# Second loop of a fused two-layer graph kernel: how the count banks are begun, Pool's pause, and ACT's first pairs

### Which function is being tuned?

```python
h = maximum(layernorm(x), 0)
x = x + attention_layer(h, edges, edge_attr)        # first loop
h = maximum(layernorm(x), 0)
h = logmap0(h) @ W.T + b
dinv = maximum(degree, 1) ** -0.5
msg = h[src] * (dinv[src] * dinv[dst])[:, None]
out = segment_sum(msg, dst)                         # second loop
x = x + expmap0(out)
```

### Which lines change?

A bank is no longer begun by a product with zeros over all of its 500 columns. The first tile whose 32-row window covers the whole bank runs first on it with `start=True`, and the tiles before it that touch the bank are taken just after it; so a bank's earlier products move later. The number of products with one-hots stays at 32 a count. The last bank and its copy shrink from 20 rows to 10. In Pool's `gather1` the wait before tile 7 for the seven gathers already issued is gone. ACT's first two pairs are written out ahead of its loop, which then starts at 1.

```diff
@@ -93,9 +93,14 @@
 
 ROW0 = [min(max(round((t + 0.5) * P * N / E - W / 2), 0), P - W) for t in range(T)]
 EB = 512 // NT
-CB = -(-(ROW0[-1] + W) // EB)
-FIRST = [min(t for t in range(T) if ROW0[t] + W > EB * k) for k in range(CB)]
-LAST = [max(t for t in range(T) if ROW0[t] < EB * (k + 1)) for k in range(CB)]
+ROWS = ROW0[-1] + W
+CB = -(-ROWS // EB)
+BANK_ROWS = [(EB * k, min(EB * (k + 1), ROWS)) for k in range(CB)]
+COVER = [min(t for t in range(T) if ROW0[t] <= e0 and ROW0[t] + W >= e1) for e0, e1 in BANK_ROWS]
+TOUCH = [[t for t in range(T) if ROW0[t] < e1 and ROW0[t] + W > e0] for e0, e1 in BANK_ROWS]
+COUNT_ORDER = [sorted([(k, t) for k in range(CB) for t in TOUCH[k] if max(t, COVER[k]) == now],
+                      key=lambda kt: (kt[0], kt[1] != COVER[kt[0]], kt[1])) for now in range(T)]
+LAST = [[t for now in COUNT_ORDER for k, t in now if k == bank][-1] for bank in range(CB)]
 ROUND = 12582912.0
 SC = H + C + 1
 TILES = GROUPS * T
@@ -274,7 +279,6 @@
         src_hi = runs(place(late, 0))
         src_key = runs(place(late, 1))
         iota_key = place(late, 2, NT * W // 2).bitcast(F16)
-        zeros_b = place(late, 4, 256)[0:1, :].bitcast(BF16)
         oh_keys = [ST[:].rearrange("p a t e -> p (a t e)").bitcast(BF16),
                    fwd_reset8[:].rearrange("p g h t -> p (g h t)").bitcast(BF16)]
 
@@ -460,6 +464,11 @@
             bank = [ps_q[0], ps_q[1], ps_s[0], ps_s[1], ps_b, ps_r, turned[1]][i // 4]
             return bank[:, i % 4 * D:(i % 4 + 1) * D]
 
+        def bank_rows(k):
+
+            w = BANK_ROWS[k][1] - BANK_ROWS[k][0]
+            return count_banks[k][:, 0:NT * w].rearrange("p (h e) -> p h e", e=w)
+
         def known(g):
 
             return isinstance(g, int)
@@ -709,8 +718,6 @@
                 if not (known(n) and n < 2):
                     wait_apart(pool, s_agg1, 2 * n - 2, (s_tab[0], 32 * 3))
                 for t in range(T):
-                    if t == HALF:
-                        wait_apart(pool, s_g1[j], 8 * T * (n - j) + 16 * t, (s_tab[0], 32 * 3))
                     pool.indirect_dma_start(out=kv[:, j, t, 0:D], out_offset=None, in_=hs_tab,
                                             in_offset=bass.IndirectOffsetOnAxis(ap=idx[:, j, t:t + 1], axis=0))\
                         .then_inc(s_g1[j], 16)
@@ -1231,7 +1238,7 @@
             for k in range(0, NT * W, P):
                 w = min(P, NT * W - k)
                 M_.mark(V.tensor_scalar(iota_key[:, k:k + w], iota[:, 0:w], float(k), None, ALU.add))
-            M_.then(V.memset(zeros_b, 0.0))
+            M_.sync()
 
 
             stats(M_, s_x2l)
@@ -1250,7 +1257,7 @@
                     square_norm(i - 1)
             square_norm(NT - 1)
             M_.sync()
-            V.memset(counts[:, :, CB * EB:P], 0.0).then_inc(s_cblank, 1)
+            V.memset(counts[:, :, ROWS:P], 0.0).then_inc(s_cblank, 1)
 
             v_, y_, t_, nc_, q_, ser, at_, a_ = [sm[:, i, :] for i in range(8)]
 
@@ -1479,8 +1486,7 @@
                     act.wait_ge(s_agg1, 2 * n - 1)
                 for k in banks:
                     act.wait_ge(s_cnt, CB * n + k + 1)
-                    A.copy(counts[:, :, EB * k:EB * (k + 1)],
-                           count_banks[k][:, 0:NT * EB].rearrange("p (h e) -> p h e", e=EB)).then_inc(s_cntc, 1)
+                    A.copy(counts[:, :, BANK_ROWS[k][0]:BANK_ROWS[k][1]], bank_rows(k)).then_inc(s_cntc, 1)
 
             with act.If_eq(in_order, 1):
                 one_hots1(0, 0)
@@ -1497,7 +1503,9 @@
                         one_hots1(n + 2, j)
                     norm_part(2 * n + 1)
 
-                with act.Fori(0, DG // 2 - 1) as m:
+                pair(0, 0)
+                pair(1, 1)
+                with act.Fori(1, DG // 2 - 1) as m:
                     pair(2 * m, 0)
                     pair(2 * m + 1, 1)
                 pair(DG - 2, 0, far=False)
@@ -1692,16 +1700,14 @@
                 for t in range(T):
                     if t % 4 == 0:
                         pe.wait_ge(s_ohr, 2 * T * n + 2 * min(t + 4, T))
-                    keys = oh_key(t).rearrange("p (h w) -> p h w", w=W)
-                    for k, bank in enumerate(count_banks):
-                        if FIRST[k] == t:
-                            M.matmul(bank[:, 0:NT * EB], zeros_b[:, 0:P], zeros_b[:, 0:NT * EB], start=True, stop=False)
-                        e0, e1 = max(ROW0[t], EB * k), min(ROW0[t] + W, EB * (k + 1))
-                        if e0 < e1:
-                            mm = M.matmul(bank[:, 0:NT * EB].rearrange("p (h e) -> p h e", e=EB)[:, :, e0 - EB * k:e1 - EB * k],
-                                          oh_node[:, t, :], keys[:, :, e0 - ROW0[t]:e1 - ROW0[t]], start=False, stop=LAST[k] == t)
-                            if LAST[k] == t:
-                                mm.then_inc(s_cnt, 1)
+                    for k, tile in COUNT_ORDER[t]:
+                        keys = oh_key(tile).rearrange("p (h w) -> p h w", w=W)
+                        r0, r1 = BANK_ROWS[k]
+                        e0, e1 = max(ROW0[tile], r0), min(ROW0[tile] + W, r1)
+                        mm = M.matmul(bank_rows(k)[:, :, e0 - r0:e1 - r0], oh_node[:, tile, :],
+                                      keys[:, :, e0 - ROW0[tile]:e1 - ROW0[tile]], start=tile == COVER[k], stop=tile == LAST[k])
+                        if tile == LAST[k]:
+                            mm.then_inc(s_cnt, 1)
 
             def carried(g, b):
```

### What did one profiled run look like?

How to read it: one execution, slowest core, us unless ns; L and a number is a source line. 1 busy time by engine, 2 the same in 40 slices (tenths; PEclk the granted TensorE clock), 3 DMA queues, 4 the chain that set the end, 5 groups by cost and what they waited for, 6 DMA issues and landing times.

```text
span 1244.7 us, 20346 instructions
## 1 busy us (share of the span) xinstructions
PE 924.2 (74%) x4860; PEld 765.0 (61%) x4860; DVE 750.7 (60%) x2772; ACT 394.7 (32%) x1091; POOL 630.5 (51%) x629
## 2 busy tenths in 40 slices
PE   4367687686686868688888687745788888878877
PEld 2156576576575758677777576633565666666665
DVE  8655466565564756667666475587355654655554
ACT  1602232232242222322323232044334533533541
POOL 0266655655655556556676555004654554555451
PEclk9757566666676666666666675667788878888888
DMA  5543333433433433434353343012121111112111
GB/s 146 184 134 111 110 92 108 125 91 96 123 98 91 130 107 107 122 99 137 103 136 109 97 127 94 10 54 83 47 51 43 49 49 44 47 46 51 44 46 31
DMA packets 87847, 111.19 MB, mean 89 GB/s; under 512 B 20788, under 2 KB 65792, under 8 KB 87808
## 3 DMA queue, kind: packets, MB, share of 16 engines
q0 software_dynamic: 26624, 68.20, 20.4%
q1 hardware_dynamic: 61191, 42.64, 11.6%
HBM read 99.83 MB, written 10.95 MB: 89 GB/s over the span
## 4 chain that ended last, share of the span: by engine, by line
PE 56%; DVE 15%; issue 13%; another core or an unknown queue 9%; DMA 3%; POOL 2%; ACT 1%; DVEq 1%; ACTq 0%; SPq 0%; POOLq 0%
PE ps_q L1568 11%; PE ps_r L1718 8%; PE ps_r L1587 7%; PE ps_f L1726 6%; PE ps_f L1612 3%; PE ps_s L1701 3%; PE ps_q L1701 3%; PE ps_c L1552 2%; DVE prod L946 2%; PE ps_f L1632 1%; PE ps_f L1631 1%; DVE sc L952 1%; PE ps_c L1548 1%; DVE c L1000 1%
## 5 line engine op out<-in xcount | busy, mean ns | idle before, releaser
L679 POOL DMA_INDIRECT kv<-kv_tab,idx x416 | 431.4, 1037 | 340.5 <-issue 165.1
L714 POOL DMA_INDIRECT kv<-hs_tab,idx x208 | 198.8, 956 | 249.3 <-DMA hs_tab<-qkv 80.1
L1568 PE MATMUL ps_q<-qwin,ST 128*128 128x128 f32 x832 | 200.9, 422 | 77.3 <-DVE prod L946 52.2
L1392 ACT ACTIVATE S<-iota,nloc 128x128 f32<-128x128 f32 x384 | 122.1, 389 | 414.6 <-PE ps_r L1587 346.2
L1568 PEld LDWEIGHTS ps_q<-qwin,ST 128*128 128x128 f32 x832 | 176.1, 314 | 82.6 <-DVE prod L946 53.4
L1718 PE MATMUL ps_r<-qkv,xt 128*128 128x128 f32 x800 | 106.6, 287 | 59.1 <-issue 35.7
L1587 PE MATMUL ps_r<-wv,S 128*128 128x137 f32 x832 | 148.2, 348 | 0.0
L1587 PEld LDWEIGHTS ps_r<-wv,S 128*128 128x128 f32 x832 | 146.0, 259 | 0.5
L1718 PEld LDWEIGHTS ps_r<-qkv,xt 128*128 128x128 f32 x800 | 98.1, 199 | 69.7 <-issue 42.2
L1058 DVE TENSOR_TENSOR x<-ps_f,xwin 128x128 f32<-128x128 f32 x32 | 9.3, 292 | 157.3 <-remote 77.6
L946 DVE TENSOR_TENSOR prod<-kv,ps_q 128x512 f32<-128x512 f32 (+1 forms) x128 | 74.4, 582 | 42.6 <-remote 22.3
(11 more groups left out here) (245 smaller groups left out, 1419.2 us busy)
## 6 DMA issues: line engine op xcount, KB each, us to landing
dloc_b<-dloc_tab SPq DMA_DIRECT2D x32, 416.0 KB
kv<-kv_tab,idx POOLq DMA_INDIRECT x416
attr_s<-in_attr SPq DMA_DIRECT2D x32, 192.0 KB
kv<-hs_tab,idx POOLq DMA_INDIRECT x208
kv_tab<-qkv SPq DMA_DIRECT2D x5, 640.0 KB, 4.0
x_tab<-x SPq DMA_DIRECT2D x32, 64.5 KB
qwin<-q_tab SPq DMA_DIRECT2D x32, 64.0 KB
xwin<-in_x SPq DMA_DIRECT2D x32, 64.0 KB
```

The costliest lines, as they stand in the source:

```text
L679: pool.indirect_dma_start(out=kv[:, b, t, :], out_offset=None, in_=kv_tab, in_offset=bass.IndirectOffsetOnAxis(ap=idx[:, b, t:t + 1], axis ...
L714: pool.indirect_dma_start(out=kv[:, j, t, 0:D], out_offset=None, in_=hs_tab, in_offset=bass.IndirectOffsetOnAxis(ap=idx[:, j, t:t + 1], ax ...
L1392: A.activation(S[:, b, t, :], iota[:], ACT.Abs, bias=nloc[:, g, t:t + 1] if known(g) else nloc[:, bass.ds(g, 1), t:t + 1].rearrange("p g t ...
L1568: mm = M.matmul(ps_q[c % 2][:, (t - t0) * D:(t - t0 + 1) * D], ST[:, b, t, :], qwin[:, b, :], start=True, stop=True)
```

### How long did it take before?

| what | value |
|---|---|
| measured, median of 3 runs | 1249.17 us (1239.73 to 1252.66) |
| the profiled execution | 1246.89 us, span 1244.7 us |
| mean granted TensorE clock | 0.721 |
| busy share: PE, DVE, ACT, POOL | 74%, 60%, 32%, 51% |
| chain that ended last, by engine | PE 56%, DVE 15%, issue 13% |
| second loop | about 853 to 1244 us of the span, some 24 us for a pair |

### What was predicted before the run?

The second loop was taken as bound by PE, one pair after another at 24 us; 1249 - 30 (zero products) - 4 (last bank's copy) = 1215 us, less some give-back from bunching, forecast 1220 us, range 1175 to 1264.

### Faster or slower?

The edit cost 7.3% of the run time.

The changed kernel took 1334.59 us (median of 10 runs, 1323.5 to 1340.4), the kernel before 1244.54 us in its ten runs: a ratio of 1.0728, 95% interval 1.0678 to 1.0778. The change made the kernel about 7% slower. The range ended at 1264 us. Some executions of a kernel are a per cent or more slower than its others; the ratios leave those out, the medians don't.

What follows compares the result with a forecast made beforehand.

Steps and rivals of the forecast that it cites:

- The gain from the zero products: Second loop, PE's chain: 96 zero products at 0.31 us each go, saving 30 us.
- The last bank's copy: ACT's copy in the second loop: 0.60 us falls to about 0.35 us, 0.25 us on each of 15 counts, 4 us.
- Pool's pause: Pool's gathers, second loop: the 2.30 us wait isn't on the chain, but its removal is the uncertain part.
- The likeliest case: Second loop: removing Pool's wait of 2.30 us, off the chain, costs nothing; faster by over 1% had chance 0.68.
- The other case: Second loop: thirteen gathers in one run starve PE, 5 us a pair lost, 2 gained, about 1295 us; chance 0.20.
- The argument against that case: Second loop: PE doesn't starve in the six gathers after the pause; no size of its own.
- The clock: PE after the gaps: granted clock 0.50, where it was 1.00; gathered sums 5.3 us against 3.1 in the last pair.

### Why was the prediction wrong?

**The main cause.** The slowdown comes from the pause that was taken out of Pool's gathers, and from nothing else in the change. Taken out of the kernel before by itself it cost 9.1% (1379.87 us against 1263.49); put back into the changed kernel it gave 1250.91 us, 0.7% faster than the same 1263.49. While Pool issues gathers one on another, PE gets its instructions late: after some 47 products of the counted sums (37 in the first pair, 50 and the first carried product in the next) it goes on by single ones, with weight loads and products each issued 0.7 us or a multiple of it after the last (a load at 1029.65, its product at 1030.36, the next load at 1031.07). This ends soon after the run of gathers. With seven gathers, the pause and six gathers the "issue" in front of PE's products was 41.7 us in the second loop, 2.6 us a pair; with thirteen in one run, and 26 in the first, it was 162.2 us, 10.1 us a pair. In the pair at 1014 us the starved stretch was 12.9 us long.

The second loop in one profiled execution of each kernel, from Pool's first gather to the end:

| | with the pause | without |
|---|---|---|
| rest of the kernel as before | 391.8 us | 503.1 us |
| rest of the kernel as changed | 380.6 us | 471.2 us |

What lies ahead of the loop took 850 to 856 us in three of these four executions and 875 us in the one with 503.1, so the loop tells more than the whole time. Without the pause the loop is longer by 111.3 us in the one kernel and by 90.6 us in the other.

**The gain from the zero products.** The prediction had 96 products with zeros at 0.31 us, 30 us, all on the chain, and 34 us with the smaller copy. In the kernel that was measured this held: with the pause out of both, the loop was 31.9 us shorter without the zero products (503.1 to 471.2); the whole times, by their ratios (1.0906 and 1.0728), differ by some 22 us, give or take 12. But the prediction counted it for a kernel whose pairs run on as before, and there it failed: with the pause in place PE was busy for 41.8 us less, while its waits for ACT's bank copies grew from 23.1 to 45.6 us and issue by 8.0 us, and the loop got 11.2 us shorter (391.8 to 380.6), not 34. In the pair looked at, the count ends before ACT has begun its first copy, and six copies follow one another ahead of the sums.

**The last bank's copy.** Estimated at 0.35 us, measured at 0.40 to 0.43 us against 0.60. Right in kind, and too small to matter here.

**Pool's pause.** The likeliest case took it as neutral, since the pause isn't on the chain. This is the step that failed, and it decided the sign. The chain showed the gaps as bare issue and not as Pool's, yet their end stood beside the pause. The other case, that thirteen gathers in one run starve PE until the last has landed, was given a chance of 0.20 and is what happened. It had 5 us lost a pair, less 2 gained, and 1295 us; the loops show 7.0 us lost a pair (111.3 over 16 pairs) and 2.0 gained, 5.0 net, and the kernel took 1334.59 us. So its mechanism and its gain were right, and its loss was too small. Part of the loss is the first pair: the gathers of two pairs ran as one row of 26 from 850 to 882.5 us, and PE crept from 863 to 887 us.

**The argument against that case.** The prediction held against it that PE didn't starve in the six gathers after the pause. That was no evidence about thirteen in one run. PE starved only after some 40 to 50 products issued beside gathers, as if it had a reserve of instructions that a run drains and a break refills. This fits these runs: with three pauses no gap was left, although Pool still had one run of seven a pair, in which PE waited for rows and issued its 26 products late. But such a reserve is argued from the gaps and stands in no row.

**The clock.** The prediction read that starving costs PE twice, once in the gaps and once in slower products after them, and this held. The granted clock was 1.00 until 1024 us in the pair at 1014 us and 0.50 from 1028 on, after a stretch in which PE was busy for under a quarter of the time, and the 24 products that then ran freely took 5.29 us, against 3.07 us for 26 at full clock in the last pair of the kernel before. The Trainium skill, "TensorE: Matmul & The Clock Gate", section "What's actually happening", says that the throttled state is the default and activity releases it; the trace agrees, with 0.50 after the starved stretch and a mean of 0.79 in the loop where it was 0.85.

**What stays open.** No row names what PE waits for in an issue gap. The Trainium skill, "Runtime: NRT & Kernel Launch", section "Instruction fetch mechanics", says that each engine's sequencer fetches its instructions over a DMA queue of its own in blocks of 16 KiB, and that crossing into a new block is mostly hidden. No run here shows that the gaps are such fetches. As far as the profile records them there are too few for one in each gap: its DMA queues of kind "instruction" carried 30 packets, 0.34 MB, in the whole execution of the changed kernel, while PE's products have 130 issue gaps in the second loop alone. Whether Pool's making of descriptors or the fetching of many small ones holds the other engines up wasn't separated either; with half the bytes in each gather the kernel took 1330.4 us and the gaps 160.8.

### What carries over to other kernels?

A wait that is on no chain can still be what lets others run: before taking one out, look at what the other engines do just before it and after it, above all where "issue" gaps end beside it. A long unbroken run of indirect DMAs on Pool can starve the other engines: in the pair at 1014 us small operations of DVE stood 1.4 and 2.0 us apart, put down to no engine of the core, and ACT's tanh began 2.65 us after its input was ready. Three breaks in thirteen gathers took PE's gaps away, but each break costs Pool about 2 us, and then PE waited 89.9 us for rows; so the number of breaks is a balance between Pool's pace and PE's. Beside the length of a run it seems to count how much the other engines have to issue in it, as the run of seven suggests that left PE no gap; no run varied this by itself. And time taken off PE is kept only if the engine that empties its banks keeps up.

### What did the runs show of the hardware that was not expected?

- Beside gathers in an unbroken run PE issued single instructions some 0.7 us apart, with the DMA engines busy for only 0.19 to 0.20 of the time.
- The stall doesn't depend on the bytes: 160.8 us of issue gaps with rows of 256 bytes, 162.2 us with 512.
- It grows faster than the run of gathers: 2.6 us of issue gaps a pair with runs of seven and six, 10.1 us with one of thirteen. A run of seven in which PE issued only some 28 products left no gap.
